# Spreading the preparation of an adapter over a tile, with its maximum over the partitions on TensorE

**Trace summary.** One profiled execution on the slowest core, in us unless ns is written; L12 is line 12 of the kernel. 1 busy time (PEld: TensorE's weight loads), 2 busy tenths in 40 slices (PEclk: granted clock), 3 DMA queues, 4 the chain that ended last, 5 costly groups with the idle time before them and its releaser, 6 DMA issues.

```text
span 1392.6 us, 25113 instructions
## 1 busy us (share of the span) xinstructions
PE 1291.4 (93%) x7415; PEld 674.5 (48%) x7416; DVE 677.0 (49%) x1645; ACT 599.3 (43%) x724; POOL 9.3 (1%) x36
## 2 busy tenths in 40 slices
PE   3789999999999999999998998998999998999977
PEld 2345444554554554455444554554544554544534
DVE  5864357343536434463654536334436335436352
ACT  5752465226344226534566344226244226243441
POOL 0000000000000000000000000000000000000000
PEclk9889999999999999999999999999999999999999
DMA  7505350252351153425444351152442252532501
GB/s 285 190 1 161 85 177 20 61 182 46 75 168 38 39 182 106 121 61 173 144 116 112 66 177 34 42 182 46 117 126 48 45 165 56 162 71 61 166 16 31
DMA packets 153670, 144.64 MB, mean 104 GB/s; under 512 B 135632, under 2 KB 135760, under 8 KB 144432
## 3 DMA queue, kind: packets, MB, share of 16 engines
q1 hardware_dynamic: 26768, 112.36, 24.1%
q10 hardware_dynamic: 126880, 31.99, 12.6%
HBM read 95.57 MB, written 16.78 MB: 81 GB/s over the span
## 4 chain that ended last, share of the span: by engine, by line
issue 90%; POOLq 5%; PE 2%; DVE 1%; DVEq 0%; ACT 0%; POOL 0%; SPq 0%; DMA 0%; ACTq 0%
PE psY L1152 1%; POOLq L262 1%; POOLq L263 1%; POOLq L261 1%; PE psZ L1259 1%; POOLq L266 1%; POOLq L55 0%; POOLq L418 0%; DVEq L710 0%; POOLq L407 0%; POOL wall L408 0%; DMA consts<-in_consts 0%; ACT w L430 0%; SPq L359 0%; PE psS L1144 0%
## 5 line engine op out<-in xcount | busy, mean ns | idle before, releaser
L1152 PE MATMUL psY<-w,x1T 128*128 128x512 f16 x1584 | 366.0, 387 | 0.0
L1152 PE MATMUL psY<-w,x3T 128*128 128x512 f16 x1488 | 331.3, 379 | 1.0 <-DVE xs L780 0.9
L1259 PE MATMUL psZ<-w,x2T 128*128 128x512 f16 x1296 | 286.7, 381 | 5.0 <-DVEq L710 5.0
L1152 PEld LDWEIGHTS psY<-w,x1T 128*128 128x128 f16 x1584 | 155.6, 100 | 174.9 <-issue 13.5
L1152 PEld LDWEIGHTS psY<-w,x3T 128*128 128x128 f16 x1488 | 145.5, 98 | 180.0 <-issue 16.5
L1259 PEld LDWEIGHTS psZ<-w,x2T 128*128 128x128 f16 x1296 | 125.0, 98 | 160.7 <-issue 15.3
L692 DVE SCALAR_TENSOR_TENSOR w<-raw,wscale,w 128x2048 f32 (+1 forms) x64 | 147.8, 2349 | 43.0 <-ACT w L430 35.6
L765 DVE SCALAR_TENSOR_TENSOR parts<-xs,scale,parts 128x1024 f16<-128x1024 f32 x96 | 123.1, 1282 | 69.3 <-ACT parts L474 69.3
L430 ACT ACTIVATE w<-raw,wscale 128x2048 f32 (+1 forms) x64 | 126.2, 1996 | 52.9 <-DVE wscale L666 52.9
L474 ACT ACTIVATE parts<-xs,scale 128x1024 f16<-128x1024 f32 x96 | 110.2, 1148 | 60.5 <-DVE scale L732 60.5
L437 ACT ACTIVATE x3T<-raw 128x2048 bf16<-128x2048 f32 x60 | 114.6, 1910 | 34.0 <-issue 32.6
(11 more groups left out here) (159 smaller groups left out, 971.1 us busy)
## 6 DMA issues: line engine op xcount, KB each, us to landing
raw<-in_W SPq DMA_DIRECT2D x64, 1024.0 KB, 6.5
xs<-in_x SPq DMA_DIRECT2D x64, 256.0 KB, 3.4
out<-xs SPq DMA_DIRECT2D x64, 256.0 KB, 3.0
w<-in_W SPq DMA_DIRECT2D x8, 1024.0 KB, 8.0
w<-in_W SPq DMA_DIRECT2D x64, 16.0 KB, 2.0
w<-in_A SPq DMA_DIRECT2D x1, 640.0 KB, 3.5
w<-in_A SPq DMA_DIRECT2D x1, 544.0 KB, 12.0
x3T<-in_B SPq DMA_DIRECT2D x1, 512.0 KB, 10.2
```

Source lines behind the costliest of these rows:

```text
L1152: nc.tensor.matmul(psY[:, n * BANK:n * BANK + BANK], xt[:, xp, k, :], w[:, wp, k * D + n * BANK:k * D + n * BANK + BANK], start=(k == 0 an ...
L1259: last = nc.tensor.matmul(psZ[:, cols], xT[1][:, xp, k, :], weights2(v, wp, k, n), start=start, stop=stop)
```

**Starting point.**

| what | value |
|---|---|
| time, median of 3 (lowest to highest) | 1396.12 us (1396.05 to 1398.66) |
| the profiled execution's own time | 1394.41 us |
| its span | 1392.6 us |
| TensorE matmul busy | 1291.4 us (93%) |
| VectorE busy | 677.0 us (49%) |
| ScalarE busy | 599.3 us (43%) |
| GpSimd busy | 9.3 us (1%) |
| granted TensorE clock, mean | 0.982 |

**Reference program.**

```python
x = x + einsum('bct,bcd->bdt', x, W0[adapter])                     # L0: 64x64 weight per entry
x = x + einsum('bsi,oi->bso', x, W1) \
      + 0.5 * einsum('bsr,or->bso', einsum('bsi,bir->bsr', x, A1[label]), B1)   # L1
x = x + einsum('bsi,boi->bso', x, W2[adapter])                     # L2: 1024x1024 weight per entry
x = x + einsum('btd,od->bto', x, W3) + 2.0 * lora_out              # L3: top 2 of 8 experts gated,
                                                                   # logits biased by the language
```

**Change tried.**

- The adapter's loads are issued by ScalarE at the head of a tile, and the DMA transposes of x1 and x2 by SyncE.
- ScalarE takes the maxima of chunks 0 and 1 ahead of the copy of the gated low-rank product, of chunk 2 ahead of x1's high part, and of chunk 3 after layer 3. It writes the high halves of chunks 0 and 1 before x3's bound and of chunks 2 and 3 after x3's copies. Behind a mixed tile it waits for the end of layer 2 with the first of them.
- In every tile TensorE transposes the column of maxima to a row between the halves of layer 2 and, six matmuls into the second half, spreads the row's maximum over the partitions. VectorE reduces the row. GpSimd serves only a tile's second new adapter.
- VectorE writes the low half of chunk 0 before x3's sum, and of chunks 1 to 3 after x3's low part, ahead of the next x2.
- In layer 1 TensorE transposes the low-rank product halfway through the first half, takes the low-rank matmul of the first half at its end, and then transposes x3.
- In layer 3 the transposes of the gated product come after two blocks of the second half, not after six.

```diff
@@ -317,20 +319,13 @@
...
-            def load_adapter(u, which):
-                flag, r, ad = ((N_1, R_1, AD_1), (N_2, R_2, AD_2))[which]
-                n = sp.value_load(ctl[0:1, flag, bass.ds(u, 1)], min_val=0, max_val=1)
-                prior = sp.value_load(ctl[0:1, r, bass.ds(u, 1)], min_val=0, max_val=W2.shape[0] - 1)
-                a = sp.value_load(ctl[0:1, ad, bass.ds(u, 1)], min_val=0, max_val=W2.shape[0] - 1)
-                with sp.If(n > 0):
-                    for c in range(NCHUNK):
-                        cols = slice(c * WCHUNK, c * WCHUNK + WCHUNK)
-                        sp.wait_ge(whi_ready, split_before(prior) - NCHUNK + c + 1)
-                        sp.wait_ge(wlo_ready, split_before(prior) - NCHUNK + c + 1)
-                        sp.dma_start(raw[:, cols], W2[bass.ds(a, 1)].rearrange("a p n -> (a p) n")[:, cols]
-                                     ).then_inc(raw_loaded[c], 16)
+            def transpose_parts(n, u):
+                sp.wait_ge(hi_ready[n], u + 1)
+                sp.wait_ge(lo_ready[n], u + 1)
+                sp.sem_inc(transpose_due, 1)
+                sp.dma_start(xT_of(n, u)[:, :, :, :].rearrange("p a k n -> p (a k) n"),
+                             parts[:, :, :].rearrange("p a n -> p (a n)"), transpose=True).then_inc(xT_ready[n], 16)
...
@@ -383,14 +378,15 @@
             load_w3()
             sp.dma_start(b3raw, B3).then_inc(b3_loaded, 16)
             tile_loads(2)
-            load_adapter(2, 0)
+            transpose_parts(1, 1)
+            transpose_parts(0, 2)
             store(0)
             with sp.Fori(2, NT - 1) as t:
                 tile_loads(t + 1)
-                load_adapter(t, 1)
-                load_adapter(t + 1, 0)
+                transpose_parts(1, t)
+                transpose_parts(0, t + 1)
                 store(t - 1)
...
         @block.scalar
...
-            def transpose_parts(n, u):
-                act.wait_ge(lo_ready[n], u + 1)
-                nc.scalar.copy(waited[:, :], onecol[:, :])
-                act.drain()
-                act.dma_start(xT_of(n, u)[:, :, :, :].rearrange("p a k n -> p (a k) n"),
-                              parts[:, :, :].rearrange("p a n -> p (a n)"), transpose=True).then_inc(xT_ready[n], 16)
+            def load_adapter(prior, a):
+                for c in range(NCHUNK):
+                    cols = slice(c * WCHUNK, c * WCHUNK + WCHUNK)
+                    act.wait_ge(whi_ready, split_before(prior) - NCHUNK + c + 1)
+                    act.wait_ge(wlo_ready, split_before(prior) - NCHUNK + c + 1)
+                    act.dma_start(raw[:, cols], W2[bass.ds(a, 1)].rearrange("a p n -> (a p) n")[:, cols]
+                                  ).then_inc(raw_loaded[c], 16)
...
-            def tile_end(t, n, prior, slot):
+            def next_adapter(t):
+                n, prior, slot = new_adapter(act, t + 1, 0)
+                a = adapter_id(t + 1, 0)
+                mixed = act.value_load(ctl[0:1, VARIANT, bass.ds(t, 1)], min_val=0, max_val=3) >> 1
                 with act.If(n > 0):
-                    act.wait_ge(l3_done, t)
-                    bound_adapter(prior, over_x3T)
-                row_bound(2, t)
-                high_part(2, t)
-                with act.If(n > 0):
-                    high_adapter(prior, slot, [0, 1])
-                copy_transposed(2, t)
-                copy_lowT(t + 1)
-                with act.If(n > 0):
-                    high_adapter(prior, slot, [2])
-            n, prior, slot = new_adapter(act, 2, 0)
-            tile_end(1, n, prior, slot)
-            def tile_step(t, last):
-                n, prior, slot = new_adapter(act, t, 0)
-                second = has_second(act, t)
+                    load_adapter(prior, a)
+                return n, prior, slot, mixed
+            def x2_parts(t):
                 row_bound(1, t)
                 gate_exp(t - 1)
                 high_part(1, t)
+            def tile_step(t, n, prior, slot, mixed):
+                x2_parts(t)
                 with act.If(n > 0):
-                    high_adapter(prior, slot, [3])
-                transpose_parts(1, t)
-                second_adapter(t, second)
+                    bound_adapter(prior, over_x1T, [0, 1])
                 copy_hgT(t - 1)
-                if last:
-                    row_bound(2, t)
-                    high_part(2, t)
-                    copy_transposed(2, t)
-                    return
-                n, prior, slot = new_adapter(act, t + 1, 0)
                 row_bound(0, t + 1)
+                with act.If(n > 0):
+                    act.drain()
+                    bound_adapter(prior, over_x1T, [2])
                 high_part(0, t + 1)
-                transpose_parts(0, t + 1)
-                tile_end(t, n, prior, slot)
+                with act.If(n > 0):
+                    act.wait_ge(l3_done, t)
+                    bound_adapter(prior, over_x3T, [3])
+                    act.wait_ge(l2_done, mixed + t)
+                    high_adapter(prior, slot, [0, 1])
+                row_bound(2, t)
+                high_part(2, t)
+                copy_lowT(t + 1)
+                copy_transposed(2, t)
+                with act.If(n > 0):
+                    high_chunks(slot, [2, 3])
+            tile_step(1, *next_adapter(1))
             with act.Fori(2, NT - 1) as t:
-                tile_step(t, False)
-            tile_step(NT - 1, True)
+                second_adapter(t)
+                tile_step(t, *next_adapter(t))
...
@@ -676,8 +669,22 @@
...
-            def weight_scale_end(prior, slot):
+            def next_scale(t, n, prior, slot):
+                with dve.If(n > 0):
+                    weight_max(at_adapter(prior), 0)
+                dve.drain().then_inc(tmax_ready, 1)
+                dve.wait_ge(trow_done, t)
+                nc.vector.tensor_reduce(wrow[:, :], psU[0:1, ROW_AT:ROW_AT + P], X, ALU.max).then_inc(trowmax_ready, 1)
+                with dve.If(n > 0):
+                    dve.wait_ge(tcast_done, t)
+                    dve.sem_inc(wall_ready, 1)
+                    weight_scale_of(at_adapter(prior), psU[:, CAST_AT:CAST_AT + 1], slot + SLOT)
+                    adapter_low(prior, slot, [0])
...
@@ -875,44 +881,30 @@
...
-            def tile_step(t, last):
-                n, prior, slot = new_adapter(dve, t, 0)
-                second = has_second(dve, t)
+            def x2_and_gates(t):
                 add_x2(t)
                 choose_experts(t - 1)
                 row_scale(1, t)
                 weigh_experts(t - 1)
                 split_low(1, t)
                 gate_rows(t - 1)
-                with dve.If(n > 0):
-                    adapter_low(prior, slot, range(NCHUNK // 2, NCHUNK))
-                second_adapter(t, second)
-                if last:
-                    row_unscale(1, t)
-                    add_x3(t, False)
-                    row_scale(2, t)
-                    split_low(2, t)
-                    make_out(t - 1)
-                    return
+            def tile_step(t):
+                x2_and_gates(t)
                 add_x1(t + 1)
+                n, prior, slot = new_adapter(dve, t + 1, 0)
                 row_unscale(1, t)
                 row_scale(0, t + 1)
                 split_low(0, t + 1)
                 make_out(t - 1)
-                tile_end(t)
-            def tile_end(t):
-                n, prior, slot = new_adapter(dve, t + 1, 0)
-                with dve.If(n > 0):
-                    weight_max(at_adapter(prior), 0)
+                next_scale(t, n, prior, slot)
                 add_x3(t, False)
                 make_low(t + 1)
                 row_scale(2, t)
                 split_low(2, t)
                 with dve.If(n > 0):
-                    weight_scale_end(prior, slot)
-                    adapter_low(prior, slot, range(NCHUNK // 2))
+                    adapter_low(prior, slot, range(1, NCHUNK))
+                second_adapter(t + 1)
 
...
         @block.tensor
...
-            def low_rank1(t):
+            def low_rank1(t, n):
                 pe.wait_ge(lowT_copied, t + 1)
-                for n in range(HALVES):
-                    low_rank(n, [(lowT[:, :], b1)], l1_done)
+                low_rank(n, [(lowT[:, :], b1)], l1_done)
...
-                product(xT[0], w1, 0, range(K))
...
+                product(xT[0], w1, 0, FIRST)
+                pe.wait_ge(hgT_copied, t - 1)
+                low_transpose(t)
+                product(xT[0], w1, 0, SECOND)
+                low_rank1(t, 0)
                 transposes(2, t - 1)
-                product(xT[0], w1, 1, BEFORE)
-                if tiles_before == 2:
-                    pe.wait_ge(hgT_copied, t - 1)
-                low_transpose(t)
-                product(xT[0], w1, 1, AFTER)
-                low_rank1(t)
+                product(xT[0], w1, 1, range(K))
+                low_rank1(t, 1)
...
-                product(xT[2], w3, 1, BEFORE)
```

(149 more changed lines are left out.)

8 lines of the change are left out of this document (removed).

**Outcome.** The kernel needs nearly the same time, 0.43% more.

| what | before | after |
|---|---|---|
| time, median of 13 | 1396.05 us (1393.3 to 1398.94) | 1402.59 us (1397.87 to 1404.61) |
| span of the profiled execution | 1392.6 us | 1401.4 us |
| TensorE matmul busy | 1291.4 us (93%) | 1310.5 us (94%) |
| granted TensorE clock, mean | 0.982 | 0.977 |

The ratio is 1.0043, 95% interval 1.0031 to 1.0055: the change made the kernel slower by about 6 us.

A forecast was written before the change was run, and what follows sets the result against it. TensorE was taken to bound the kernel, so only its idle time and pace matter. A gain of 63 us less costs of 49 us (12, 29 and 8) left 14 us: 1380 us, range 1356 to 1398.

The forecast's parts named there:

- The waits for x3's low part and for the copied low-rank product go, and with them some slow matmuls: 63 us: TensorE in the loop: both waits go, 53 us, and slow matmuls after half of fifteen waits, about 10 us.
- The 10 us allowed for slow matmuls: TensorE after its waits: a slow stretch costs 1.4 us, for half of the fifteen about 10 us.
- Two small matmuls in layer 2 of each tile: 0.4 us, 12 us in all: TensorE, layer 2: two small fp32 matmuls cost about 0.4 us per tile, 12 us over 30 tiles.
- A low half ahead of x3's sum makes x3 about 1 us late, and behind mixed tiles the scale waits for the end of layer 2: some 15 and 8 us: VectorE ahead of x3's sum: x3 about 1 us late in 15 tiles; scale's wait behind mixed tiles, some 8 us.
- The low halves of chunks 2 and 3 hold x2's sum so that layer 3 starts about 1 us late: VectorE behind x3's copies: low halves delay x2's sum, so layer 3 starts about 1 us late in 15 tiles.
- The way to a slower time: VectorE's three low halves ahead of x2 come 3 us later; 15 tiles lose 5 us each: 1410 us, slower 0.16.
- the term of some 15 us: Layer 3's start about 1 us late in 15 tiles, its part of the 29 us for both delays.
- 30 us for 2 us in 15 tiles: x3 and layer 3 each about 1 us late behind a new adapter; the prediction itself gave 29 us.

**Why the prediction was wrong.**

Main cause of the measured outcome: the change puts all of VectorE's four low halves of a new adapter ahead of its sum for x2, where only two stood before, and TensorE cannot start layer 3 before that sum. The sum comes 1.2 us sooner after the start of layer 1 than it did (17.90 us in place of 19.09 us), but TensorE, freed of its waits in layer 1, is ready for it 4.1 us sooner (17.13 us in place of 21.21 us). That costs 32.6 us of waits ahead of layer 3, 10.2 us of slow matmuls after them and some of the 5.8 us at x2's transpose. Layer 3 and the way to it lose 32.6 + 16.6 us, and with 16.5 us for two small matmuls in layer 2 that outweighs the 59.2 us that layer 1 gains. With chunk 3's low half alone moved behind x2's sum, the changed kernel took 1383.3 us (ratio 0.991 to the kernel before); with that low half moved behind the gates as well, chunk 3's load issued later and no register loads added, 1365.3 us (0.9779). The change as it stands took 1402.6 us (1.0043).

Point by point:

- *The waits for x3's low part and for the copied low-rank product go, and with them some slow matmuls: 63 us.* Right. Both waits are gone from the loop (2.7 us are left ahead of it), and layer 1 was 59.2 us shorter, the new delays in it included. The kernel before with only the new order of TensorE in layer 1 kept waiting and gained 8.8 us there, so the order alone was not the reason; the other 50 us came only together with the spread preparation. The 10 us allowed for slow matmuls were about right: before the change they followed six of the fifteen waits and cost 0.8 to 1.7 us each, some 8 us in all. In the other nine tiles TensorE waited 1.4 to 1.6 us for the copied low-rank product instead, which is why layer 1 took about 18 us in all fifteen.
- *Two small matmuls in layer 2 of each tile: 0.4 us, 12 us in all.* The mechanism was right and the size was off: 0.52 us in a usual tile and 0.75 us in a mixed one (a tile whose two entries have different adapters), 16.5 us. With both taken out, layer 2 was back at 10.37 us.
- *A low half ahead of x3's sum makes x3 about 1 us late, and behind mixed tiles the scale waits for the end of layer 2: some 15 and 8 us.* Both were cheaper. Layer 1 is 13.78 us behind a new adapter against 13.50 us elsewhere, some 4 us in all, since the new order of layer 1 wants x3 later. Only one of the four mixed tiles is followed by a new adapter; there ScalarE's high halves did stand until layer 2 had ended, TensorE waited 2.9 us for the low-rank product, and layer 1 took 18.30 us, 4.8 us more.
- *The low halves of chunks 2 and 3 hold x2's sum so that layer 3 starts about 1 us late.* This is the step that failed. The place was right and the size was not: layer 3 started 2.27 us late in each of fourteen tiles behind a new adapter. The low halves ended when TensorE was already through with layer 0 (682.96 and 682.90 us in one such tile of the trace), and 0.72 us of dispatch and the 1.28 us of the sum came on top. The prediction counted nothing after such a wait; in six of the fourteen tiles the next matmuls ran at the lower granted clock, 8.34 us for 30 in place of 6.64 us. So the term of some 15 us was 49.2 us (32.6 us ahead of layer 3 and 16.6 us in it). With chunk 3's low half cut to 32 columns and nothing else in VectorE's order changed, the waits for x2's sum fell from 34.9 to 11.0 us, no start of layer 3 in the loop was slow, and the time was 1385.8 us.
- *The way to a slower time: the low halves come out 3 us later than reckoned, each of 15 tiles loses 5 us, and the pace drops again.* It came in kind and not in size: layer 3 started 1.3 us later than reckoned, the pace dropped in six of fourteen tiles, and the time was 1402.6 us for the 1410 us given, at a chance of 0.16.

The forecast was nearer than its worst term by luck. The term ahead of layer 3 was some 34 us too small; layer 1 came out some 19 us better than forecast (59.2 us, against 63 less 15 and 8), and that hid over half of it. The prediction's own terms, with 30 us for 2 us in 15 tiles, also sum to 1383 us and not to the 1380 us it gave, which is small beside this. The gain and the costs were each a sum of some fifty to seventy us, so an error of one us in a wait that recurs in fourteen tiles, and what followed that wait, was enough to turn the sign.

On the slow matmuls: the Trainium skill, "TensorE: Matmul & The Clock Gate", in the section "Wait — 56ns, not 53.3ns?", gives 426.7 ns from start to start at 512 columns on the lower clock and 215.7 ns on the full one. The trace agrees: of the 18 matmuls that took 5.42 us behind a wait before the change, the first seven started 0.43 us apart and most others 0.22 us, and the 30 that took 6.64 us without a wait started 0.22 us apart.

What stays open: why only six of fourteen equal waits were followed by the lower clock; how much of the 7.7 us that are left in layer 3, in the run of 1365.3 us, belongs to ScalarE's loads ahead of x2's bound and how much to the slower transpose; and what makes up the 6.6 us that layer 2 loses there beyond the two small matmuls. Spreading the preparation without the new order of layer 1 wasn't tried.

**What to carry to other kernels.**

When work is moved off one wait, look up in the same trace what the engine that takes it does next, and when the bounding engine wants that; here 4.6 us of VectorE (chunks 2 and 3) that were harmless behind x2's sum cost over 40 us ahead of it, once TensorE came 4 us sooner. A wait that is taken away upstream brings the bounding engine sooner to the next one: compare how much sooner each engine now comes to where they meet. A wait that comes back in every second tile has to be sized to a few tenths of a us, dispatch included, before a gain of the same order is set against it. An operation that only some tiles need is dear if every tile carries it on the engine that bounds the kernel, as the two matmuls here (16.5 us), and so are register loads in the middle of a chain.

**What the runs showed of the hardware.**

- TensorE's granted clock fell to the 1.2 GHz level after idle times of 2.10 to 2.13 us ahead of layer 3 in six of fourteen cases (0.60 over the 4.3 us behind one of them), and each time the next 30 matmuls took 1.70 us more. After idle times of 0.35 to 0.76 us in the same place, in the run that cut chunk 3's low half to 32 columns, the 30 matmuls kept the full pace in all fourteen cases.
- A DMA transpose of x2 landed 4.3 us after its issue when alone, and 8.1 us after it while an adapter's four loads of 1 MB were under way. In the timeline after, where a row of a DMA shows how long its issue took, that is 2.01 and 6.08 us:

```profile
605.38 2.01 SPq L327 DMA_TRANSPOSE x2T<-parts  x1
...
639.90 2.26 ACTq L499 DMA_DIRECT2D raw<-in_W  x4
...
646.50 6.08 SPq L327 DMA_TRANSPOSE x2T<-parts  x1
```

  The loads were on ScalarE's queue and the transposes on SyncE's, so another queue did not keep them apart. With one of the four loads issued later, in the run of 1365.3 us, most such transposes landed after 5.8 to 6.1 us. The Trainium skill, "Trainium Kernel Development and Optimization", in the section "Key Constraints", states that DMAs from the queues of SyncE, ScalarE and GpSimd all run on the same 16 DMA engines and interleave; the trace agrees in that the transposes slowed down, by 4.3 and 8.1 us.
- With four register loads of VectorE between the gates and its sum for x1, VectorE stood idle ahead of that sum for 72.9 us in 29 tiles, without a releaser; with the loads out of that place, and the order of the work the same, for 19.1 us. That is some 1.9 us in each tile, and the kernel took 1365.3 us in place of 1407.3 us.
